# Last head projected undivided, first chunk's causal masks on VectorE, and a reordered start, in a fused attention and post-norm kernel

### What is the reference?

```python
Q = (x @ Wq.T).reshape(t, 16, 8);  k = x @ Wk_down.T;  v = x @ Wv_down.T
logits = einsum('thl,sl->hts', einsum('thd,hdl->thl', Q, q_to_latent), k) / 8
attn = softmax(where(causal, logits, -1e30))
heads = einsum('htl,hld->thd', einsum('hts,sl->htl', attn, v), v_up)
x = layernorm(x + heads.reshape(t, 128) @ Wout.T)
out = layernorm(x + (e4m3(x) @ e4m3(weight).T + bias))
```

### What does the change do?

The last head of the last chunk is no longer divided and turned before its projection. The other 15 heads are turned and projected apart, with x added (`turn_others`, `attend_others`, `add_others`); the last head's undivided sums go from PSUM to SBUF and at once through `w_last`, whose extra column carries the sum; VectorE divides the result while it adds it to the rest. The last unit's mask is put on block by block. In the last two halves the normalisation subtracts the mean and multiplies in one instruction, without a shift worked out first, and GpSimd normalises half 0 for itself. In chunk 0 VectorE adds the masks, and the four mask matmuls of a tile go. Two of VectorE's subtractions (third parts 2 and 3) move into the slots 1 and 5, two DMA issues from SyncE to ScalarE, two ScalarE copies behind others. TensorE does three sets of four 32-bit products of 512 columns after the first unit's max tiles, and one more set of products at the very start.

```diff
+    SUBTRACT_AT = {1: 2, 5: 3}
@@ sync
-            direct_k(2)
-            sp.dma_start(k_dram[0, :, 2, :, :]..., k_parts[:, 0, 2, :]).then_inc(last_parts_stored, 16)
...
+                if g == LAST_WEIGHTS_AT + 40:
+                    sp.wait_ge(last_weights_preset, BC + 1)
+                    for q in range(BC):
+                        sp.dma_start(w_last[q * VW:q * VW + D, q, 0:E], woutT[OTHERS:E, :]).then_inc(last_weights_loaded, 16)
@@ gpsimd
+            def mask_last_unit():
+                for r in range(BC):
+                    g = NT - BC + r
+                    d = probs[:, g % P_RING * CW + r * BT:g % P_RING * CW + (r + 1) * BT]
+                    pool.wait_ge(t_exped, g + 1)
+                    pool.affine_select(out=d, in_=d, compare_op=ALU.is_ge, fill=0.0, base=0,
+                                       pattern=[[1, BT]], channel_multiplier=-1).then_inc(masked, 1)
...
-            for a in range(2):
-                pool.wait_ge(y_ready, BC * HALVES + a + 1)
-                add_bias(half(y, a), y_biased, 0)
+            pool.wait_ge(z_inverted, 1)
+            for t in range(2):
+                b = (NC - 1) * BC + t
+                ins = pool.tensor_scalar(half(y, 0)[:, t, :], half(z, 0)[:, t, :], mv[:, 0, b, 0:1], rstd[:, 0, b:b + 1],
+                                         ALU.subtract, ALU.mult)
+            ins.then_inc(first_normed, 1)
+            pool.wait_ge(first_normed, 1)
+            add_bias(half(y, 0), y_biased, 0)
@@ scalar
             take_first(3)
+            act.wait_ge(ones_ready, 1)
+            act.wait_ge(third_part, 2)
+            act.dma_start(*direct_k_rows(0, 2)).then_inc(rows_direct, 16)
+            act.dma_start(k_dram[0, :, 2, :, :]..., k_parts[:, 0, 2, :]).then_inc(last_parts_stored, 16)
             copy_whole(4)
-            take_second(2)
-            take_second(3)
             copy_whole(5)
             copy_whole(6)
             copy_whole(7)
             copy_values(0)
+            take_second(2)
+            take_second(3)
...
+                act.activation(sums[:, n % 2, :], used_bank(BANK_O[n])[:, 0:BT], ACT.Copy).then_inc(sums_copied, 1)
                 act.activation(more_sums[LAST_BLOCK, n % 2, :], ...).then_inc(sums_copied, 1)
-                act.activation(sums[:, n % 2, :], ...).then_inc(sums_copied, 1)
@@ tensor, max_tile
-                                   keys, start=True, stop=c > 0)
-                if c == 0:
-                    for m in range(0, BT, COL):
-                        mm = pe.matmul(s_bank[i % S_RING][m:m + COL, w - BT:w], ident_b[:, m:m + COL], mask[:, CW - BT:],
-                                       start=False, stop=True)
+                                   keys, start=True, stop=True)
@@ tensor, the end
-            turn_heads_half(0)
-            turn_heads_half(1)
-            attend_half(0)
-            attend_half(1)
+                if g == TURN_OTHERS_AT:
+                    turn_others()
+            attend_others()
+            attend_last(0)
+            attend_last(1)
...
+            def attend_last(a):
+                ...
+                for t in range(2):
+                    b = 2 * a + t
+                    to = s_bank[2 + a][:, t * (E + 1):(t + 1) * (E + 1)]
+                    for m in range(0, BT, COL):
+                        mm = pe.matmul(to[m:m + COL], sums[:, LAST % 2, m:m + COL], w_last[:, b, :], start=True, stop=b < BC - 1)
...
-            for _ in range(7):
+            for _ in range(8):
...
+            def stay_at_work():
+                bank = claim(BANK_M[0])
+                for _ in range(3):
+                    for m in range(0, BT, COL):
+                        pe.matmul(bank[m:m + COL, :], wqT_sb[:, m:m + COL], xT_sb[:, 0:CW], start=True, stop=True)
...
                 for c in VALUES_AT.get(g, ()):
                     project_values(c)
+                if g == START:
+                    stay_at_work()
@@ vector
-            subtract_second(2)
-            subtract_second(3)
...
                 dve.wait_ge(s_ready, i + 1)
-                if c == 0:
-                    dve.tensor_reduce(tile_max[:, u % M_RING, r, c:c + 1], s_bank[i % S_RING][:, 0:w], AX.X,
-                                      ALU.max).then_inc(s_reduced, 1)
-                    return
-                dve.wait_ge(s_reduced, REDUCED[i - 2])
+                if i >= 2:
+                    dve.wait_ge(s_reduced, REDUCED[i - 2])
                 dve.tensor_tensor_reduce(masked_scores[:, r % 2, 0:w], s_bank[i % S_RING][:, 0:w], mask[:, CW - w:], 1.0,
                                          -3.0e38, ALU.add, ALU.max, tile_max[:, u % M_RING, r, c:c + 1]).then_inc(s_reduced, 1)
...
+                dve.reciprocal(inv, projected[:, :, E]).then_inc(last_inverted, 1)
+                dve.wait_ge(last_inverted, a + 1)
+                for t in range(2):
+                    ins = dve.scalar_tensor_tensor(out=half(z, a)[:, t, :], in0=projected[:, t, 0:E], scalar=inv[:, t:t + 1],
+                                                   in1=half(z, a)[:, t, :], op0=ALU.mult, op1=ALU.add)
...
-                dve.scalar_tensor_tensor(out=shift[:, which, blocks], in0=mv[:, which, blocks, 0], scalar=-1.0, in1=rs,
-                                         op0=ALU.mult, op1=ALU.mult).then_inc(shifted, 1)
...
                 if g == START:
                     split_first_max()
+                if g in SUBTRACT_AT:
+                    subtract_second(SUBTRACT_AT[g])
```

More of the change, by code:

```diff
@@ L100, in postln_block_kernel @@
     COPY_SUMS_AT = {g + 1: n for n, g in enumerate(SUMS_AT)}
[L101 to L104, removed]
+    LAST = len(TRIPLETS) - 1
+    ADD_MORE_AT = {g + 2: n for n, g in enumerate(SUMS_AT[:LAST])}
+    TURN_SUMS_AT = {g + 4: n for n, g in enumerate(SUMS_AT[:LAST])}
+    INVERT_AT = {g + 5: n for n, g in enumerate(SUMS_AT[:LAST])}
+    SCALE_AT = {g + 7: n for n, g in enumerate(SUMS_AT[:LAST])}
+    TURN_OTHERS_AT = NT - 1
+    OTHERS = E - D
     EARLY = 4
@@ L113, in postln_block_kernel @@
     X_AT = {first + 4 * b: c * BC + b for c, first in enumerate((46, 150, 330, 500)) for b in range(BC)}
+    SUBTRACT_AT = {1: 2, 5: 3}
     PARTS_AT = {70: 4, 86: 5, 130: 6, 146: 7}
+    LAST_WEIGHTS_AT = F[3 * H + 8]
+    assert LAST_WEIGHTS_AT > max(PARTS_AT) + 10
     TURN_HEADS_AT = {SUMS_AT[6 * c + 5] + 11 + 3 * a: 2 * c + a for c in range(NC - 1) for a in range(2)}
@@ L305, in postln_block_kernel @@
         z_inverted = sem("z_inverted")
-        z_shift = sem("z_shift")
         y_ready = sem("y_ready")
@@ L326, in postln_block_kernel @@
         last_parts_stored = sem("last_parts_stored")
+        last_weights_preset = sem("last_weights_preset")
+        last_weights_loaded = sem("last_weights_loaded")
+        others_ready = sem("others_ready")
+        last_projected = sem("last_projected")
+        last_inverted = sem("last_inverted")
+        first_normed = sem("first_normed")
+        last_biased = sem("last_biased")
         weights_ready = sem("weights_ready")
@@ L524, in _, with preset_last_weights @@
             pool.wait_ge(constants, 7)
+            def preset_last_weights():
+                pool.wait_ge(third_part, 2 * NC)
+                pool.memset(w_last, 0.0).then_inc(last_weights_preset, 1)
+                pool.wait_ge(last_weights_preset, 1)
+                for q in range(BC):
+                    pool.affine_select(out=w_last[:, q, E:E + 1], in_=w_last[:, q, E:E + 1], compare_op=ALU.not_equal, fill=1.0,
+                                       base=-(q * VW + SUM), pattern=[[-1, 1]], channel_multiplier=1).then_inc(last_weights_preset, 1)
             def copy_values(u):
@@ L629, in _ @@
                 for u in range(NU):
-                    if F[u + 1] + 1 == g:
+                    if F[u + 1] + 1 == g and u < NU - 1:
                         mask_unit(u)
@@ L645, in _ @@
                     add_more(ADD_MORE_AT[g])
-                if g in SCALE_AT and SCALE_AT[g] < len(TRIPLETS) - 1:
+                if g in SCALE_AT:
                     scale_heads(SCALE_AT[g])
+                if g == NT - BC + 1:
+                    mask_last_unit()
+                if g == LAST_WEIGHTS_AT:
+                    preset_last_weights()
                 if g in ADD_X_AT:
@@ L808, in _ @@
                     round_ffn(LINEAR_AT[g])
-            copy_heads_half(0)
-            copy_heads_half(1)
+                if g in COPY_MAX_AT and g not in TURN_AT:
+                    copy_max(COPY_MAX_AT[g])
             deviation(0, 0, z_moments, z_dev)
@@ L932, in value_diagonal @@
                 d = F[u] + BC * c
-                if step == 0:
-                    if c == 0:
-                        begin_values(u)
-                    pe.wait_ge(masked, u + 1)
+                last = u == NU - 1
+                if step == 0 and c == 0:
+                    begin_values(u)
+                if step == 0 or last:
+                    pe.wait_ge(masked, u + 1 + step)
                 for q in range(step, BC):
```

(71 more changed lines are left out.)

38 lines of the change are left out of this document (13 added, 25 removed).

### What does the profiler show before the change?

One profiled execution on the slowest core, in us unless ns is written; L12 is line 12 of the kernel. 1 busy time (PEld: TensorE's weight loads), 2 busy tenths in 40 slices (PEclk: granted clock), 3 DMA queues, 4 the chain that ended last, 5 costly groups with the idle time before them and its releaser, 6 DMA issues.

```text
span 452.0 us, 24986 instructions
## 1 busy us (share of the span) xinstructions
PE 424.4 (94%) x10620; PEld 280.1 (62%) x10620; DVE 383.3 (85%) x865; ACT 384.7 (85%) x806; POOL 188.6 (42%) x533
## 2 busy tenths in 40 slices
PE   8899999999989899999999999999999999999971
PEld 4566656665656576666666675676666667767540
DVE  4798899898989989989898999899899999988017
ACT  3689988898989789898989897899989999999952
POOL 6666657758873322833531312126426112122011
PEclk9999999999999999999999999999999999999995
DMA  4554431302231200200202001000201000000000
GB/s 134 126 148 140 99 89 57 83 14 67 65 76 56 66 3 5 55 3 25 70 4 67 4 3 55 5 3 4 57 3 39 15 4 4 4 4 3 3 4 24
DMA packets 13167, 19.06 MB, mean 42 GB/s; under 512 B 2044, under 2 KB 9588, under 8 KB 13056
## 3 DMA queue, kind: packets, MB, share of 16 engines
q1 hardware_dynamic: 12408, 16.60, 14.0%
q0 software_dynamic: 416, 0.70, 0.7%
q10 hardware_dynamic: 232, 0.16, 0.1%
HBM read 11.63 MB, written 4.19 MB: 35 GB/s over the span
## 4 chain that ended last, share of the span: by engine, by line
PE 63%; DVE 13%; ACT 11%; issue 5%; POOL 3%; DMA 2%; SPq 1%; ACTq 0%; DVEq 0%; POOLq 0%
PE t_bank L891 20%; PE t_bank L898 19%; PE s_all L872 19%; ACT probs L733 9%; DVE tile_max L1145 7%; ACT q_aug L746 2%; DVE masked_scores L1158 2%; PE t_bank L950 1%; DMA k_parts_dram<-k_parts 1%; PE t_bank L838 1%; DMA q2l_sb<-in_q2lT 1%; PE s_all L876 1%; PE t_bank L970 1%; PE t_bank L959 1%; DMA k_aug<-k_parts_dram 1%
## 5 line engine op out<-in xcount | busy, mean ns | idle before, releaser
L733 ACT ACTIVATE probs<-t_bank 128x512 f32<-128x512 f32 (+3 forms) x640 | 315.6, 537 | 41.4 <-PE t_bank L891 27.8
L891 PE MATMUL t_bank<-q_aug,k_aug 99*32 99x512 bf16 (+3 forms) x2560 | 244.3, 350 | 3.0 <-ACT q_aug L746 0.8
L1145 DVE TENSOR_REDUCE tile_max<-s_all 128x2 f32<-128x1024 f32 x192 | 229.2, 1216 | 19.0 <-PE s_all L872 16.7
L872 PE MATMUL s_all<-k_aug,q_aug 72*32 72x512 bf16 (+3 forms) x2560 | 238.2, 349 | 5.0 <-DVE tile_max L1145 3.5
L898 PE MATMUL t_bank<-probs,v_head 128*32 128x128 f32 x4352 | 234.6, 272 | 3.8 <-POOL probs L553 3.2
L898 PEld LDWEIGHTS t_bank<-probs,v_head 128*32 128x32 f32 x4352 | 143.1, 110 | 64.7 <-issue 5.8
L872 PEld LDWEIGHTS s_all<-k_aug,q_aug 72*32 72x32 bf16 x2560 | 75.3, 96 | 40.9 <-DVE tile_max L1145 29.6
L1158 DVE CUSTOM_DVE_ANT_0 masked_scores<-s_all,mask 128x128 bf16<-128x128 f32 x192 | 85.5, 482 | 9.6 <-PE s_all L872 2.2
L891 PEld LDWEIGHTS t_bank<-q_aug,k_aug 99*32 99x32 bf16 x2560 | 75.7, 94 | 28.2 <-ACT q_aug L746 9.6
L553 POOL TENSOR_SCALAR_AFFINE_SELECT probs<-probs 128x512 f32<-128x512 f32 x64 | 40.8, 638 | 38.5 <-ACT probs L733 22.4
L541 POOL CAST max_parts<-neg_max 128x4 bf16<-128x4 f32 x63 | 12.2, 194 | 99.6 <-DVE neg_max L1164 99.3
(11 more groups left out here) (128 smaller groups left out, 240.7 us busy)
## 6 DMA issues: line engine op xcount, KB each, us to landing
q_aug<-q_parts_dram SPq DMA_DIRECT2D x14, 288.0 KB
k_aug<-k_parts_dram SPq DMA_DIRECT2D x42, 96.0 KB
k_aug<-k_aug SPq DMA_DIRECT2D x12, 108.0 KB
q_parts_dram<-q_parts SPq DMA_DIRECT2D x10, 128.0 KB, 2.5
k_parts_dram<-k_parts SPq DMA_DIRECT2D x10, 128.0 KB, 3.2
xT_sb<-in_xT SPq DMA_DIRECT2D x4, 256.0 KB, 3.5
x_sb<-in_x SPq DMA_DIRECT2D x16, 64.0 KB, 3.0
out<-z SPq DMA_DIRECT2D x3, 256.0 KB, 2.5
```

The lines of the kernel that those rows point to most:

```text
L733: act.activation(probs[:, p + o:p + CW], used_bank(BANK_T[g])[:, o:CW], ACT.Exp).then_inc(t_exped, 1)
L872: mm = pe.matmul(s_bank[i % S_RING][m:m + COL, 0:w], q_aug[0:ROWS, u % Q_RING, r * BT + m:r * BT + m + COL], keys, start=True, stop=c > 0)
L891: mm = pe.matmul(bank[m:m + COL, o:CW], k_aug[0:MAXED, j // BC, h, j % BC * BT + m:j % BC * BT + m + COL], q_aug[0:MAXED, u % Q_RING, o:CW ...
L1145: dve.tensor_reduce(tile_max[:, u % M_RING, r:r + 2, cc], scores, AX.X, ALU.max).then_inc(s_reduced, 1)
```

### How fast was the old version?

| | |
|---|---|
| median of 3 runs | 454.29 us (453.44 to 455.5) |
| profiled execution | 453.82 us, span 452.0 us, mean granted clock 0.986 |
| busy share | TensorE (PE) 94%, VectorE (DVE) 85%, ScalarE (ACT) 85%, GpSimd (POOL) 42% |
| chain of waits, by engine | PE 63%, DVE 13%, ACT 11%, issue 5%, POOL 3%, DMA 2% |

### What happened to the run time?

The edit saved 0.6% of the run time.

| | before | after |
|---|---|---|
| median of 5 runs | 454.46 us (453.44 to 455.5) | 450.65 us (450.13 to 452.41) |
| ratio | | 0.994, interval 0.9913 to 0.9967: 2.7 us less (1.5 to 4.0) |
| profiled execution | 453.82 us, span 452.0 | 452.41 us, span 450.6 |

The profiled execution of the changed kernel is the longest of its five.

What follows compares the result with a forecast made beforehand. The prediction took the serial end chain and a start with VectorE nearly full as deciding: about -4.6 us at the end and +3.3 us at the start, net -1.3 us, giving 453.0 us, range 449.5 to 456.5.

Steps and rivals of the forecast that it cites:

- -4.6 us at the end: Chain from the last mask to the last projection: moments 3.7 us sooner, four 0.17 us shifts and GpSimd's bias wait gone.
- +3.3 us at the start: Start: second unit's max tiles delayed and VectorE loaded more, 5.2 us; about 1 us falls into idle time, 0.9 us may return.
- the moments of both halves 3.7 us sooner: End: most of the 0.65 us mask and 0.89 us value products removed; transpose, division and turning leave the path.
- 0.9 us saved behind them: End, behind the moments: four shifts of 0.17 us go and GpSimd's bias no longer ends the wait; 0.9 us.
- The products ahead of the first maxima: Start, TensorE: three sets take about 2.6 us against 0.77 us idle, so the second unit's max tiles come 1.7 us later.
- The masks on VectorE: Chunk 0: accumulator reads cost some 2.1 us over 25 tiles; the missing mask matmuls may return 0.9 us.
- the 83 ns: Chunk 0, VectorE: each tile costs 83 ns more for the accumulator read, some 2.1 us over 25 tiles.
- VectorE full at the start: Start: VectorE nearly full, busy 11.17 of 12 us, so added work there mostly costs time; later ScalarE leads.
- The third parts: Start, VectorE: the two subtractions moved into slots 1 and 5 add 1.4 us.
- The strongest way to slower: All of chunk 0: VectorE binds, 5.3 us of reads beside 3.1 us, only 1 us absorbed: 457.1 us; chance of slower 0.23.

### Why was the prediction right, and where a step of it failed?

It forecast 453.0 us, 1.3 us less than before, as the sum of -4.6 us at the end and +3.3 us at the start. Measured were 450.65 us, a ratio of 0.994, 2.7 us less.

**The main cause: the chain behind the last exponential is shorter.** With the new end alone the kernel took 449.78 us beside 453.9 us, 4.6 us less (3.1 to 6.2); with everything else of the change and the old end it took 455.82 us, 2.2 us more (0.8 to 3.6). Together that is -2.4 us, and the whole change measured -2.7 us. So the two terms had the right signs, and the start was charged 1.1 us too much. That the end came to the 4.6 us forecast is in part luck, since its pieces came out otherwise, as the next paragraph shows. And where the 2.2 us are lost is open: in the one profile of the new start with the old end, the last exponential came at 432.9 us, 0.3 us sooner than before, and the end took 20.1 instead of 18.8 us.

**The end, piece by piece.** The forecast had the moments of both halves 3.7 us sooner and 0.9 us saved behind them. Behind them it is 0.9 us (9.9 to 9.0 us). Up to them the two profiles show only 2.2 us (8.9 to 6.7 us after the start of the last exponential). The step that failed: the prediction let the last unit's value products run ahead of its last mask and left the turning of the 15 heads off the path. In the program TensorE turns them first (0.87 us), then does 36 value matmuls (1.09 us), then projects (0.90 us), one behind the other. The four mask blocks were through one after the other up to 435.72 us, 0.1 us before the turning was; so the value matmuls of the earlier blocks were what the turning held back. In all, profiles show 2.8 to 4.5 us for the end: the new one took 15.7 us behind the last exponential in each of seven, the old one 18.4 to 20.1 us in four. Two things lengthened the old end. Where the clock fell earliest, the heads were turned in 1.39 instead of 1.12 us, and VectorE's last instruction ended 0.3 us later after the last exponential than before. And in two of the four profiles the two stores of the output took 2.2 and 2.3 us in the median to land instead of 1.8 us, which makes 0.8 and 1.0 us of the 19.2 and 20.1 us there. Whether this is why the median of the end alone says 4.6 us, at the upper edge, is not shown.

**The products ahead of the first maxima.** They were charged with 1.7 us, the delay of the second unit's max tiles, and that is their delay: without them the first exponential started at 18.7 us instead of 20.4 us. But the kernel took the same, 451.1 us beside 450.7 us. Without the products the granted clock fell to one half from 20.7 to 27.5 us; with them it fell at 24.3 us for 3.4 us, or at 24.1 us for 6.8 us. The step that failed: the prediction took the clock as given. The Trainium skill, "TensorE: Matmul & The Clock Gate", section "What's actually happening", says that TensorE is throttled by default and that activity releases the throttle. The traces agree in part: TensorE had stood idle for 1.0 us from 22.7 to 23.7 us ahead of the fall at 24.1 us, and with products put into its idle time the clock stayed up; but in the kernel before it stood idle for 0.97 us, up to 21.66 us, and the clock did not fall.

**The masks on VectorE.** Charged with 1.2 us: 83 ns for one more accumulator read in each of 25 tiles, 2.1 us, less 0.9 us for the missing mask matmuls. In the old start they cost 1.9 us (0.9 to 3.0), so the number stands there, but by luck. The step that failed is the 83 ns: the read runs beside the end of its own reduction and the start of the next, and four masked reductions in a row took 1.73 us where four plain ones had taken 1.69 us. By these two, 25 tiles cost about 0.25 us, an estimate, and not 2.1 us. In the new start the masks are a gain: with them back on TensorE the changed kernel took 453.15 us, a ratio of 0.9979 (0.9958 to 1.0001) to the kernel before, where the changed kernel has 0.994 (0.9913 to 0.9967); that is about 2 us more. So the cost of this part depends on what it is combined with, which a sum of terms can't hold. In the old start, without the mask matmuls, the clock fell from 22.0 to 28.9 us, while it stayed up in all three profiles of the old start with them; VectorE then waited 2.7 us for TensorE from 18 to 30 us, before 1.2 us. That the fall is all of the 1.9 us is not shown, nor why the sign turns in the new start.

**VectorE full at the start.** The prediction took VectorE as the limit there, and where the clock holds it is. With six more sets of products in TensorE's idle time, so that the clock stayed up, VectorE waited 0.2 us in the 12 us from 24 to 36 us. What the start lost by it is small: the first to the twenty-fifth exponential took 17.8 us, beside 17.0, 16.9 and 17.7 us in the three profiles of the old start. The kernel took 450.62 us, the same as the changed one beside it (450.73 us), whose clock was at one half for 3.4 us of that in its profile. So that fall was free, since TensorE had idle time to lose behind VectorE. Longer falls may not be. Of the changed kernel's 17 executions five, with a mean granted clock of 0.983 to 0.985, took 452.2 to 453.3 us, and the twelve others, at 0.987 or more, 450.0 to 451.2 us. The one of the five that has a profile had a fall of 6.8 us and took 18.7 us for the same exponentials; but its first exponential was 1.1 us later too, and with the masks back on TensorE it was 18.7 us with a fall of 3.4 us. The seven executions of the filled kernel took 450.2 to 451.4 us; whether the fill keeps the longer ones away, seven can't show.

**The third parts.** Each projection is split into three bf16 parts, and a subtraction on VectorE leaves the third. The two such subtractions moved into the loop were charged with 1.4 us of VectorE's time. With them back ahead of the loop, and ScalarE's two copies with them, the changed kernel took 451.7 us, about 1 us more. The prediction looked at VectorE alone: ahead of the loop the copies delay the last projections' way out of PSUM, and in the profile the first unit's max tiles waited 0.56 us for them, ending about 1 us later (15.8 instead of 14.7 us). That this wait is the whole difference is not shown.

**The strongest way to slower** was that VectorE binds through all of chunk 0, with 457.1 us. It did not come: from the 33rd exponential on, at 42 to 45 us, the changed kernel took 389.5 and 389.9 us to the last, the three with the old start 390.4 to 390.7 us, so nothing was lost behind that point. Its price of 5.3 us for the accumulator reads rested on the same 83 ns. Two ScalarE DMA issues and the maxima copied last were not tried by themselves.

### What carries over to other kernels?

Price the serial end of a kernel from its last bulk instruction, and follow each engine's program order there: work that is called "beside the path" is on it when it stands ahead of the last products in the same queue. At a start where one engine is full, a second one at half clock may cost nothing, and keeping it busy to hold the clock may buy nothing; see who is full before paying for filler. A row's duration is not yet a cost: price an added instruction from the spacing of a run of them, since an accumulator read of 83 ns added about 10 ns a tile here. Parts of a start that share engines don't add: masks moved to VectorE cost 1.9 us in one surrounding and gained about 2 us in the other.

### What did the hardware show that was not expected?

Work taken off TensorE can take its clock down. In the three profiles of the old start with its mask matmuls the clock stayed up at 20 to 31 us; with the masks moved, or the start reordered, it fell to one half in all seven profiles without filler; six sets of bf16 products in the gap kept it up. The longest idle time ahead of a fall doesn't tell them apart: it was 1.0 us in the changed kernel's first profile (1.01 us up to 23.67 us), and in the kernel before, whose clock stayed up, TensorE stood idle as long:

```profile
21.66 0.24 PE L872 MATMUL s_all<-k_aug,q_aug 72*32 72x128 bf16 x4 [0.97 <-DMA k_aug<-k_parts_dram]
```

The first rise differs as well, for one and the same kernel. The first two projections of the changed kernel, in its two profiles:

```profile
5.55 1.76 PE L882 MATMUL t_bank<-xT_sb,wqT_sb 128*32 128x512 f32 x8
...
7.13 1.03 PE L882 MATMUL t_bank<-xT_sb,wkh_sb 128*32 128x512 f32 x8
```

```profile
5.20 1.06 PE L882 MATMUL t_bank<-xT_sb,wqT_sb 128*32 128x512 f32 x8
6.08 1.04 PE L882 MATMUL t_bank<-xT_sb,wkh_sb 128*32 128x512 f32 x8
```

In the first the clock rose at 7.0 us and the first exponential came at 21.43 us, in the second at 3.8 us and 20.37 us. The rise does not decide the first exponential alone: with the masks back on TensorE the clock rose at 4.1 us, and the first exponential came at 21.62 us. The Trainium skill, "TensorE: Matmul & The Clock Gate", section "What's actually happening", says that the moment of the rise varies, by 500 ns either way. The two profiles agree that it varies, but by 3.2 us. An eighth set of products at the very start did not change the time (ratio 0.9997).
